# A routed transformer layer on one core: gate logits from extra projection columns, and the last weights loaded from another queue

## What was changed

With x1 = (r - mean) * rstd and r = x + a Wo, the gate logits are x1 Wg = rstd * (r Wc), where Wc is Wg less the mean of its rows. So r Wc = x Wc + a (Wo Wc). The first term comes from eight more columns of the value projection (264 instead of 256) and is kept in `from_x`; the second from eight more columns of the output projection, after Wo Wc has been computed once ("fold"). The turning of x1, its eviction and the gate matmuls are gone. The exponential of the logits now stands ahead of the normalising in each chunk's steps. `Plan` has new assumed durations, and assumes that the first batch's chunks have arrived 50000 ns after their inverse is stored, where it assumed 10000. The six loads of the last weights are issued by ScalarE together, once the last values are summed; before, SyncE issued two of them ahead of the last chunk's attention loads and four behind them.

```diff
--- before.py
+++ after.py
...
@@ -178,9 +178,11 @@
 BATCH = 2
 AHEAD = 3
 SUMS = QUAD * CH // P
-RING_KINDS = ("max", "turn_max", "project", "turn", "gates", "count")
-ROUTE = ([("divide",)] + [("project", t) for t in range(TPC)] + [("root",), ("scale",), ("normalise", 0), ("normalise", 1)]
-         + [("turn", k) for k in range(DK)] + [("gates",), ("exp",), ("choose",), ("count",)])
+RING_KINDS = ("max", "turn_max", "fold_turn", "fold", "project", "count")
+FOLD = [("fold_turn",), ("fold",)]
+ROUTE = ([("divide",)] + [("project", t) for t in range(TPC)]
+         + [("root",), ("scale",), ("exp",), ("normalise", 0), ("choose",), ("normalise", 1), ("count",)])
+FIRST_LOADED = 50000
 LOADED, SPREAD, PUT_GAP, PUT = 10000, 125000, 700, 1300
 SWITCH, SEEN, PLACED, SETTLED, KEPT, EAGER, TAIL, DVE_TAIL = 200, 200, 2200, 4500, 800, 300, 9000, 15000
...
@@ -421,7 +427,8 @@
             sp.dma_start(x_rows[:, 0], rows_in[0]).then_inc(s_x[0], 16)
             for w, src in enumerate((Wq, Wk, Wqp, Wkp)):
                 sp.dma_start(raw_weights[:, w], src.rearrange("(k p) n -> p k n", p=P)).then_inc(s_w, 16)
-            sp.dma_start(weight_v[:, :], Wv.rearrange("(k p) n -> p k n", p=P)).then_inc(s_w, 16)
+            sp.dma_start(weight_v[:, :, 0:D], Wv.rearrange("(k p) n -> p k n", p=P)).then_inc(s_w, 16)
+            sp.dma_start(raw_gate[:, :], Wg.rearrange("(k p) n -> p k n", p=P)).then_inc(s_w, 16)
             for duo in range(GROUPS):
                 rows = slice(duo % HERE * DUO * HD, (duo % HERE + 1) * DUO * HD)
                 sp.dma_start(lam[rows, duo // HERE:duo // HERE + 1],
...
@@ -470,12 +477,15 @@
         def _(pe):
             pe.wait_ge(s_const, CONSTS)
             pe.wait_ge(s_w, WEIGHT_LOADS)
+            for k in range(DK):
+                mm = pe.matmul(maxima.ring[0][:, 0:NE], mean_of_rows[:, :], raw_gate[:, k], start=(k == 0), stop=(k == DK - 1))
+            mm.then_inc(s_mean, 1)
 
             def turn(i, p):
                 pe.wait_ge(s_x[p], 16 * ((i >> 1) + 1))
                 for k in range(DK):
                     if since(i, 1):
-                        pe.wait_ge(s_v, 2 * i + (k - 1))
+                        pe.wait_ge(s_v, 2 * TPC * i + 2 * (k - 1))
                     for t in range(TPC):
                         mm = pe.transpose(ps_a[k][:, t * P:(t + 1) * P], x_rows[:, p, t, k * P:(k + 1) * P], ident[:, :])
...
@@ -509,14 +519,16 @@
                     pe.wait_ge(s_tanh, 2 * i + side)
                 project(i, 2 + side, ps_h, p, s_pp)
 
-            def project_v(i, p):
-
-                for half in range(2):
-                    for t in range(2):
-                        tokens = slice((2 * half + t) * P, (2 * half + t + 1) * P)
-                        for k in range(DK):
-                            mm = pe.matmul(ps_a[half][:, t * D:(t + 1) * D], x_t[:, p, k, tokens], weight_v[:, k],
-                                           start=(k == 0), stop=(k == DK - 1))
+            def project_v(i, p, half):
+
+                if half == 0 and isinstance(i, int) and i == 0:
+                    pe.wait_ge(s_gate, 2)
+                for t in range(2 * half, 2 * half + 2):
+                    if half == 1:
+                        pe.wait_ge(s_v, 2 * (TPC * i + t - 1))
+                    for k in range(DK):
+                        mm = pe.matmul(ps_a[t % 2][:, 0:D + NE], x_t[:, p, k, t * P:(t + 1) * P], weight_v[:, k],
+                                       start=(k == 0), stop=(k == DK - 1))
                     mm.then_inc(s_vp, 1)
 
             def sum_norm(i, p, side):
...
@@ -543,9 +555,10 @@
             pipelined(pe, NCH, [
                 (lambda i, p: project_qk(i, p, Q), 1),
                 (lambda i, p: project_phase(i, p, Q), 1),
+                (lambda i, p: project_v(i, p, 0), 1),
                 (lambda i, p: project_qk(i, p, K), 1),
                 (lambda i, p: project_phase(i, p, K), 1),
-                (project_v, 1),
+                (lambda i, p: project_v(i, p, 1), 1),
                 (lambda i, p: send_more(FIRST_MORE) if i == NCH - 1 else None, 2),
                 (lambda i, p: sum_norm(i, p, Q), 2),
...
@@ -627,6 +640,10 @@
             dve.tensor_scalar(heads_mean[:, :].rearrange("p (q d h) -> p q d h", d=HD, h=DUO),
                               same_head[:, :].rearrange("p (q o h) -> p q o h", o=1, h=DUO).to_broadcast([P, HERE, HD, DUO]),
                               1.0 / HD, None, ALU.mult).then_inc(s_heads, 1)
+            dve.wait_ge(s_mean, 1)
+            mean = maxima.ring[0][:, 0:NE].rearrange("p (o e) -> p o e", o=1).to_broadcast([P, DK, NE])
+            for to in (centred[:, :], weight_v[:, :, D:D + NE]):
+                dve.tensor_tensor(to, raw_gate[:, :], mean, ALU.subtract).then_inc(s_gate, 1)
             dve.memset(v_sb[:, :, :, :], 0.0).then_inc(s_ones, 1)
             dve.wait_ge(s_ones, 1)
 
...
+                for t in range(2 * half, 2 * half + 2):
+                    dve.wait_ge(s_vp, TPC * i + t + 1)
+                    if t == 0 and since(i, 1):
                         dve.wait_ge(s_vout, 16 * i)
-                    dve.tensor_copy(v_sb[:, 2 * half:2 * half + 2, :, 0:HD].rearrange("p t h d -> p (t h) d"),
-                                    ps_a[half][:, :].rearrange("p (t d) -> p t d", d=HD)).then_inc(s_v, 1)
+                    dve.tensor_copy(v_sb[:, t, :, 0:HD], ps_a[t % 2][:, 0:D].rearrange("p (h d) -> p h d", d=HD)).then_inc(s_v, 1)
+                    dve.tensor_copy(from_x[:, TPC * i + t], ps_a[t % 2][:, D:D + NE]).then_inc(s_v, 1)
 
             def keep_qk(i, p, side):
                 dve.wait_ge(s_qkp, 2 * i + side + 1)
...
@@ -875,7 +894,10 @@
         self.events.append(("keep_inverse", n))
         g, c = divmod(n, QC)
         if g % NQ == NQ - 1:
-            self.arrived[g // NQ * QC + c] = self.free["pe"] + LOADED
+            self.arrived[g // NQ * QC + c] = self.free["pe"] + (LOADED if n >= NQ * QC else FIRST_LOADED)
+
+    def route_steps(self):
+        return FOLD + ROUTE if self.routed == 0 else ROUTE
 
     def route_due(self):
...
@@ -886,20 +908,20 @@
 
     def route_ready(self):
         due = self.route_due()
-        if due is None or ROUTE[self.at_step][0] not in RING_KINDS:
+        if due is None or self.route_steps()[self.at_step][0] not in RING_KINDS:
             return due
         return max(due, self.slot_ready(1))
 
     def route(self):
-        i, due = self.routed, self.route_due()
-        kind, *part = ROUTE[self.at_step]
+        i, due, steps = self.routed, self.route_due(), self.route_steps()
+        kind, *part = steps[self.at_step]
         if self.at_step == 0:
             self.started = self.free["pe"]
         self.events.append((kind, i, *part))
-        after, took = dict(divide=("dve", 1250), project=("dve", 800), root=("act", 1600), scale=("dve", 500), normalise=("act", 1200),
-                           turn=("act", 650), gates=("dve", 900), exp=("act", 1600), choose=("dve", 5000), count=("dve", 1200))[kind]
+        after, took = dict(fold_turn=("dve", 700), fold=("dve", 300), divide=("dve", 1250), project=("dve", 1100), root=("act", 2900),
+                           scale=("dve", 1400), exp=("act", 300), normalise=("act", 1050), choose=("dve", 3600), count=("dve", 1150))[kind]
         if kind in RING_KINDS:
-            ns = dict(project=920, turn=600, gates=2000, count=500)[kind]
+            ns = dict(fold_turn=700, fold=900, project=930, count=400)[kind]
             due = self.matmul("all", ns, max(due, self.slot_ready(1)))
             self.slots.append(self.run(after, took, due) + SEEN // 2)
             last = self.slots[-1]
@@ -907,10 +929,16 @@
             last = self.run(after, took, due) + SEEN
         if kind == "project" and part[0] == TPC - 1:
             last = self.run("dve", 900, 0) + SEEN
-        between = kind in ("project", "turn") and ROUTE[self.at_step + 1][0] == kind
-        self.due = 0 if between else last
+        if kind == "exp":
+            self.hold = last
+        if kind == "normalise":
+            last = self.hold if part[0] == 0 else self.chosen
+        if kind == "choose":
+            self.chosen = last
+            last = 0
+        self.due = 0 if kind == "project" and part[0] < TPC - 1 else last
         self.at_step += 1
-        if self.at_step == len(ROUTE):
+        if self.at_step == len(steps):
             self.puts += [(last, i, t, r) for t in range(TPC) for r in range(TOPK)]
             self.routed, self.at_step = i + 1, 0
...
@@ -1086,25 +1115,19 @@
                 routing.load(sp, i, s_store, s_kept)
                 routing.keep_rows(sp, i - 1)
             routing.keep_rows(sp, NCH - 2)
-            sp.wait_ge(s_pv, QUADS * STEPS)
-            sp.wait_ge(s_scores, QUADS * len(UNITS))
-            for to, rows in later[:2]:
-                sp.dma_start(to, rows).then_inc(routing.s_last, 16)
             routing.load(sp, NCH - 1, s_store, s_kept)
```

(169 more changed lines are left out.)

4 lines of the change are left out of this document (1 added, 3 removed).

## What the kernel has to compute

```python
def attn(x, Wq, Wk, Wv, Wo, Wqp, Wkp, lambda_raw):
    q, k, v = split(x @ Wq), split(x @ Wk), split(x @ Wv)
    ...   # q_cos, q_sin, k_cos, k_sin from softplus amplitudes and tanh phases
    scores = dot(q, k) * scale + lam * scores_phase
    attn = softmax(where(causal, scores, -inf))
    return (attn @ v).reshape(b, s, d) @ Wo

def ffn(X, W1, b1, W3, b3, W2, b2, Wg, bg, Wf, bf):
    gating = softmax(X @ Wg + bg)
    top_k_indices = argsort(gating)[..., -2:]
    h = silu((X @ W1 + b1) * (X @ W3 + b3))      # for each expert
    expert_outputs = h @ W2 + b2
    mixed = sum(topk_w * topk_out)
    return mixed @ Wf + bf

x = layernorm(x + attn(x))       # called x1 below
x = layernorm(x + ffn(x))
```

## The kernel as it stood

| quantity | value |
|---|---|
| time, median of 3 runs | 1943.61 us (1942.47 to 1957.53) |
| profiled execution: its own time, its span | 1952.01 us, 1950.3 us |
| mean granted TensorE clock, as a share of full speed | 0.940 |
| busy over the span: TensorE, VectorE, ScalarE, GpSimd | 1745.6, 1253.9, 896.9, 345.7 us |
| 25 to 130 us (preparation): TensorE, VectorE busy | 101.45, 68.94 us |
| 130 to 230 us (preparation): TensorE, VectorE busy | 92.24, 86.88 us |
| 640 to 1380 us (attention with routing): TensorE, VectorE, ScalarE busy | 678.21, 486.97, 386.34 us |
| 1380 to 1446 us (end of attention to first expert): TensorE, VectorE busy | 15.83, 16.49 us |

### Profiler output for the unedited kernel

One profiled execution on the slowest core, in us unless ns is written; L12 is line 12 of the kernel. 1 busy time (PEld: TensorE's weight loads), 2 busy tenths in 40 slices (PEclk: granted clock), 3 DMA queues, 4 the chain that ended last, 5 costly groups with the idle time before them and its releaser, 6 DMA issues.

```text
span 1950.3 us, 28346 instructions
## 1 busy us (share of the span) xinstructions
PE 1745.6 (90%) x9130; PEld 899.8 (46%) x9131; DVE 1253.9 (64%) x3023; ACT 896.9 (46%) x1052; POOL 345.7 (18%) x476
## 2 busy tenths in 40 slices
PE   6999889999999589999999999998449999999955
PEld 3544344444444244434443444443226666666634
DVE  3688886787787457767776776863135555555536
ACT  2875765555555345455544555565212212222126
POOL 0000021111210103221221231222221111111241
PEclk9999889999999889889998998998769999999978
DMA  3465343020110320230220210332551111111134
GB/s 103 158 233 184 127 154 130 22 84 7 65 47 2 121 62 29 74 96 8 73 97 7 72 55 7 110 123 85 189 200 45 43 49 43 44 48 43 46 121 154
DMA packets 104971, 163.71 MB, mean 84 GB/s; under 512 B 11136, under 2 KB 65184, under 8 KB 104480
## 3 DMA queue, kind: packets, MB, share of 16 engines
q1 hardware_dynamic: 89312, 126.76, 19.8%
q0 software_dynamic: 15552, 35.56, 5.3%
HBM read 92.10 MB, written 69.54 MB: 83 GB/s over the span
## 4 chain that ended last, share of the span: by engine, by line
PE 70%; DVE 5%; DMA 4%; ACT 4%; issue 3%; SPq 3%; POOL 1%; ACTq 0%; DVEq 0%; POOLq 0%
PE att_ps_s L1125 22%; PE exp_ps_h L1810 13%; PE att_ps_o L1144 12%; PE att_ps_m L272 9%; PE exp_ps_y L1828 6%; ACT att_probs L1184 2%; PE att_ps_m L1488 2%; SPq L1005 2%; PE exp_ps_t L1818 2%; DMA att_sums<-att_out_t 1%; DVE att_maxima L282 1%; DMA route_a_inv<-inv_rows 1%; PE att_ps_m L1362 1%; PE exp_ps_x L1799 1%; DMA att_queries<-att_max_row 1%
## 5 line engine op out<-in xcount | busy, mean ns | idle before, releaser
L1184 ACT ACTIVATE att_probs<-att_ps_s 128x1024 f32<-128x1024 f32 (+3 forms) x640 | 562.6, 895 | 507.3 <-PE att_ps_s L1125 496.6
L1125 PE MATMUL att_ps_s<-att_queries,att_keys 49*128 49x512 f32 (+3 forms) x2560 | 634.6, 569 | 34.1 <-ACT att_probs L1184 21.2
L282 DVE TENSOR_REDUCE att_maxima<-att_ps_m 128x1 f32<-128x512 f32 x768 | 487.6, 684 | 136.5 <-PE att_ps_m L272 130.9
L272 PE MATMUL att_ps_m<-att_keys,att_queries 48*128 48x512 f32 (+3 forms) x1280 | 483.6, 587 | 22.3 <-DVE att_maxima L282 10.3
L272 PEld LDWEIGHTS att_ps_m<-att_keys,att_queries 48*128 48x128 f32 x1280 | 188.8, 189 | 315.3 <-DVE att_maxima L282 144.6
L1125 PEld LDWEIGHTS att_ps_s<-att_queries,att_keys 49*128 49x128 f32 x2560 | 241.5, 193 | 158.4 <-ACT att_probs L1184 100.4
L285 DVE CUSTOM_DVE_ANT_0 att_ps_m<-att_ps_m,att_future 128x128 f32<-128x128 f32 (+3 forms) x512 | 241.0, 513 | 75.4 <-PE att_ps_m L272 73.9
L1144 PE MATMUL att_ps_o<-att_probs,att_values 128*32 128x512 f32 (+3 forms) x2560 | 277.7, 548 | 1.2 <-POOL att_probs L1261 1.1
L1810 PE MATMUL exp_ps_h<-keep_w,exp_rows_t 128*128 x568 | 257.3, 596 | 5.7 <-DVE exp_rows_t L1844 5.7
L1886 ACT ACTIVATE exp_hidden<-exp_product 128x512 f32<-128x512 f32 x71 | 44.8, 631 | 340.3 <-DVE exp_product L1869 340.3
L1261 POOL TENSOR_SCALAR_AFFINE_SELECT att_probs<-att_probs 128x512 f32<-128x512 f32 x128 | 84.1, 658 | 429.4 <-ACT att_probs L1184 429.2
(11 more groups left out here) (178 smaller groups left out, 1448.3 us busy)
## 6 DMA issues: line engine op xcount, KB each, us to landing
att_queries<-q_parts SPq DMA_DIRECT2D x64, 192.0 KB
att_keys<-k_parts SPq DMA_DIRECT2D x64, 192.0 KB
exp_rows<-sorted_rows SPq DMA_DIRECT2D x71, 129.0 KB, 2.3
v_rows<-pre_v_sb SPq DMA_DIRECT2D x8, 1024.0 KB, 4.8
q_parts<-pre_waves SPq DMA_DIRECT2D x16, 512.0 KB, 5.4
k_parts<-pre_waves SPq DMA_DIRECT2D x16, 512.0 KB, 6.1
att_values<-v_rows SPq DMA_DIRECT2D x32, 256.0 KB
out_parts<-att_out_t POOLq DMA_DIRECT2D x32, 256.0 KB, 3.1
```

The source lines that it names most:

```text
L272: pe.matmul(bank[:, 0:width], self.queries[g % 2][half, c, r, P * q:P * q + P], self.keys[g % 2][half, k, r, 0:width], start=True, stop=Tr ...
L282: dve.tensor_reduce(to, bank[:, 0:width], AX.X, ALU.max).then_inc(self.s_mr, 1)
L1125: mm = pe.matmul(score_tile(unit, first, last)[:, e], keys[g % 2][half, k // TPC, r, P * (k % TPC):P * (k % TPC) + P].bitcast(F32), querie ...
L1184: act.activation(probs[:, step % PROBS, DUO * r:DUO * r + DUO, first:last], score_tile(unit, first, last), ACT.Exp, scale=SCALE).then_inc( ...
```

## Measured

The edit saved 2.9% of the run time.

The changed kernel takes 1892.03 us (median of four runs, 1880.56 to 1900.19) against 1944.19 us before: 52 us less, a ratio of 0.9713 (95% interval 0.9646 to 0.9779). The profiled execution has a span of 1878.9 us at a mean granted clock of 0.958, where before had 1950.3 us at 0.940.

The account below looks back on a forecast made before the run. TensorE was taken to set the pace during attention, with nothing else running beside the chain after it. Sum: 1943.6 - 26 - 3 - 17 - 8 + 4 + 6 + 2 = about 1902 us, range 1884 to 1922.

Parts of the forecast that it names:

- the whole wait goes: Attention, before the first output projection: TensorE's 25.89 us standstill vanishes with FIRST_LOADED, -26 us, the forecast's largest item.
- the clock's share: Attention, first routed chunk: its sixteen output-projection matmuls no longer run slowly after the standstill, about -3 us.
- The gate work: Attention, seven chunks: transposes and gate matmuls, 7.6 and 13.6 us, leave TensorE's path, four fifths counted: -17 us.
- the shorter chain: After attention, eighth chunk: logits need only the root, not normalising, turning and projecting; 8.55 us idle before, -8 us.
- the fold: Computing Wo Wc for the extra output-projection columns: costs +2 us once.
- The slowed loads: After attention: 8 MB of weights ahead of the attention loads share DMA engines; VectorE's 13.81 us wait grows, +4 us.
- The preparation: Preparation: two large value copies become four plus four small ones per chunk, with finer TensorE waits, later start: +6 us.

## Review

### Why the forecast held in total, with two terms wrong

The forecast was 1902 us, a gain of 42; measured were 1892 us, a gain of 52. That it came so close is partly luck: two of its terms had misses of 8 and 11 us that all but cancel, and the largest term was right in kind but measured 30 or 41 us, depending on the kernel around it.

**The main cause is one number of the plan.** The list of events that orders all engines assumed that the first batch's chunks arrive 10000 ns after their inverse is stored. They arrived later, so TensorE, which takes its work in that order, stood still for 25.89 us before the first output projection, with everything behind it. In the timeline of the kernel before, the lateness is in SyncE's order of issue:

```profile
650.63 0.54 POOL L1277 DMA_DIRECT2D inv_rows<-att_inverse  x1 [4.67 <-DVE att_inverse L1217]
...
663.87 3.01 SPq L1005 DMA_DIRECT2D att_keys<-k_parts  x2
...
667.82 1.81 SPq L1471 DMA_DIRECT2D route_a_raw<-out_parts  x1
...
677.50 0.57 SPq L1473 DMA_DIRECT2D route_a_inv<-inv_rows  x1
```

The inverse is stored at 650.63 us, but SyncE issues the chunk's loads only from 667.82 us, behind its loads for the next quad, and the last at 677.50; the division could start at 687.54, 36.9 us after the store where 10 were assumed. The change sets that number to 50000. With this number alone changed, the kernel before went from 1948.05 to 1907.37 us, 41 us of the change's 52; with it alone put back, the changed kernel went from 1892.03 to 1922.09 us, and TensorE stood still for 23.92 us again. The step "the whole wait goes", forecast at 26 us, was right.

**Whether the clock's share was larger stays open.** The forecast gave 3 us to the sixteen matmuls behind the standstill, which indeed took 6.48 us before and 3.83 after. With these 3 us the standstill explains the 30 us lost when the number was put back, but only 29 of the 41 us gained in the kernel before. The windows of the kernel before (us, TensorE busy, granted clock, DMA share, GB/s; the busy times of the other engines stand between) show lower clock elsewhere in attention as well:

```profile
666.00:688.00 22.00, 0.00 (x0) 0.00 (x0) 0.46 (x1) 0.00 (x0) 0.00 (x0) 0.53 0.40 131
688.00:696.00 8.00, 7.09 (x24) 5.08 (x24) 5.06 (x11) 0.00 (x0) 0.00 (x0) 0.59 0.01 4
696.00:704.00 8.00, 6.42 (x52) 3.49 (x50) 7.18 (x21) 5.91 (x8) 1.91 (x3) 1.00 0.11 34
804.00:814.00 10.00, 10.00 (x41) 4.06 (x37) 6.17 (x13) 3.07 (x3) 2.36 (x4) 0.50 0.34 121
868.00:876.00 8.00, 6.76 (x28) 2.17 (x27) 3.58 (x8) 1.94 (x2) 0.00 (x0) 0.57 0.05 17
```

The first two lines are the standstill and the 8 us behind it. The last two have no standstill: ahead of 804 us TensorE had waited 1.66 us for VectorE, ahead of 868 and in that stretch 0.95 and 1.24 us. In each the clock is at or near the lower of its two levels (0.50 of full speed, 1.2 of 2.4 GHz). The Trainium skill, "TensorE: Matmul & The Clock Gate", section "What's actually happening", says that the throttled state is the default and that activity releases it; the trace agrees, with 0.53 while nothing ran and 1.00 from 696 us.

Added up over attention in stretches of 2 us, the shortfall of the granted clock (length times what the clock lacks of full speed) is 62.6 us before. It bounds what the clock can cost, since a low clock costs nothing while TensorE waits. Of it 13.6 us fall to 666 to 696 us (22 x 0.47 + 8 x 0.41). The remaining 49.0 us compare with 33.6 in the kernel before with the new number alone, and with 26.2 in the changed kernel. But these are single executions, and runs of one kernel differ by as much: span times one less mean clock is 78.9 to 96.8 us in the four runs of the changed kernel. By the medians of the runs (seven before, four of each other kernel) this shortfall is 112.8 us before and 92.4 with the new number alone, and 103.7 with the old number put back against 91.7 in the changed kernel. The number thus goes with 20.4 us in one pair and 12.0 in the other, of which the standstill is 13.6. So beyond the standstill between nothing and 7 us of shortfall went with it, not the 15 of the single profiles, and where the rest of the 41 us comes from was not isolated: order, small waits and clock change together.

**The gate work was near its forecast.** Two kernels have the new number and the old order of the last weights: the kernel before with the number alone changed, and the changed kernel with that order put back. They differ only in how the logits are made, with the assumed durations that go with it. Attention is 19.6 us shorter in the one with the extra columns (1073.8 against 1093.4), for 17 forecast, four fifths of 21.2 us of removed matmuls. The shortfall of the clock differs by 6.9 us between these two profiles (26.7 and 33.6), so how much of the 19.6 is the matmuls' own length is not shown to the microsecond. Sixteen matmuls of 8 columns put into each chunk of the changed kernel again, without effect on the result, cost 14 us by medians and left the shortfall of the clock at 26.7 us against 26.2. Behind attention the shorter chain gave 8.3 us (41.8 to 33.5 from division to first expert), for 8 forecast, and the fold cost 1.7 us, for 2 forecast.

**The slowed loads were mis-sized: +4 forecast, +12.1 measured** (from the last value matmul to the eighth division, 21.7 to 33.8 us). The step that failed counted the 8 MB of weights, now issued ahead of the attention loads from ScalarE, as a little more traffic. But before, the two weight blocks issued ahead had landed when the attention loads were issued (the DMA engines moved 18 GB/s in the 1.6 us from 1394.8 us), and the other four loads went behind them. The windows of three kernels from the last value matmul to the division show it. First the kernel before, then the changed kernel, then the changed kernel with the old order put back (columns as above):

```profile
1383.00:1394.00 11.00, 0.00 (x0) 0.00 (x0) 0.82 (x2) 0.00 (x0) 7.85 (x9) 0.70 0.84 276
1394.00:1404.00 10.00, 0.00 (x0) 0.00 (x0) 0.00 (x0) 0.00 (x0) 0.00 (x0) 0.50 0.74 197
```

```profile
1308.00:1322.00 14.00, 0.06 (x4) 0.00 (x0) 0.94 (x2) 1.28 (x1) 1.93 (x3) 0.57 0.95 305
1322.00:1342.00 20.00, 0.00 (x0) 0.00 (x0) 0.39 (x1) 0.00 (x0) 0.00 (x0) 0.50 0.86 297
```

```profile
1312.00:1321.00 9.00, 0.00 (x0) 0.00 (x0) 0.90 (x2) 0.00 (x0) 1.93 (x3) 0.68 0.85 264
1321.00:1332.00 11.00, 0.00 (x0) 0.00 (x0) 0.46 (x1) 0.00 (x0) 0.00 (x0) 0.50 0.72 186
```

In the changed kernel the DMA engines move 297 GB/s during the loads, or 5.9 MB in 20 us, of which the division needs 1 MB; it waits 24.69 us for them, against 12.12 with the old order. The old order, alone put back into the changed kernel, brought the stretch to 19.9 us and the time to 1870.69 us. So this part of the change costs 14 us by the stage (13.9, of which 9.1 are the loads themselves), a loss hidden inside a gain. The Trainium skill, "DMA: Bandwidth & Descriptors", section "Issuing engines are not separate DMA queues", says that DMAs from ScalarE, SyncE or GpSimd run on the same 16 DMA engines and interleave; the trace agrees, with 19.2 us from the issue of the loads to the division against 10.1 when the weights stood behind them. Whether ScalarE's queue would be as good as SyncE's with the weights issued behind the loads was not tried.

**The preparation went the other way: +6 forecast, -4.8 measured** (241.7 to 236.9 us). The price was right: the value copies grew from 10.6 to 18.3 us of VectorE (13.3 and 5.0). The step that failed took this as time on the path. TensorE waited for VectorE there, 7.6 us from 118 to 226 us before and 3.2 us after, and half of the value projection now stands where it waited. Before, in the timeline of TensorE:

```profile
143.62 1.98 PE L487 MATMUL pre_ps_q<-pre_x_t,pre_weights 128*128 128x512 f32 x4
147.08 0.87 PE L272 MATMUL att_ps_m<-att_keys,att_queries 48*128 48x512 f32 x2 [1.47 <-DVE att_maxima L285]
147.88 3.27 PE L487 MATMUL pre_ps_q<-pre_x_t,pre_weights 128*128 128x512 f32 x4
```

and in the changed kernel:

```profile
143.91 2.05 PE L530 MATMUL pre_ps_a<-pre_weight_v,pre_x_t 128*128 128x264 f32 x8
145.79 1.88 PE L497 MATMUL pre_ps_q<-pre_x_t,pre_weights 128*128 128x512 f32 x4
147.60 0.50 PE L274 MATMUL att_ps_m<-att_keys,att_queries 48*128 48x512 f32 x2
```

The idle 1.47 us is gone, and so are the slow matmuls behind it (3.27 us for what takes 1.98). From 120 to 210 us the granted clock was 0.96 before and 1.00 after. All four profiled kernels with the split projection reach the first score between 236.1 and 237.8 us, both without it at 241.0 and 241.7. No run had the split alone, so that the split is the reason is read from these lines and not isolated.

### What to carry to other kernels

In a stream ordered ahead by assumed durations, look first for the longest wait of the pacing engine and the assumption behind it: here one constant, 10 us for what took 37, was worth 30 to 41 us, more than the removal of all gate matmuls. Bulk transfers that nobody needs soon belong behind the small loads that the chain waits for; another issuing queue does not keep them apart. Added work on a busy engine is priced by what waits for it: 7.7 us more of VectorE came with 4.8 us less time, while TensorE's waits for VectorE fell by 4.4 us.

### What the runs showed of the hardware

A lower granted clock also stood behind short waits of TensorE: one of 1.66 us lay ahead of 10 us at 0.50, in which TensorE was busy throughout. Not every short wait had it behind: in the changed kernel two of 1.10 us, at 854.79 and 1028.50 us, lie in a stretch from 840 to 1090 us at 1.00. So the wait as the cause is not shown. Matmuls of only 8 moving columns, sixteen in a row at about 251 ns, left the clock as it was: with 112 of them added inside attention its shortfall was 26.7 us, against 26.2 without.
